# Attention: both score products of a half step placed behind the maxima unit on TensorE

**Profile.** How to read it: one execution, slowest core, us unless ns; L and a number is a source line. 1 busy time by engine, 2 the same in 40 slices (tenths; PEclk the granted TensorE clock), 3 DMA queues, 4 the chain that set the end, 5 groups by cost and what they waited for, 6 DMA issues and landing times.

```text
span 3307.1 us, 74850 instructions
## 1 busy us (share of the span) xinstructions
PE 3187.4 (96%) x29379; PEld 1101.2 (33%) x29379; DVE 2777.6 (84%) x2999; ACT 2591.3 (78%) x5025; POOL 697.7 (21%) x903
## 2 busy tenths in 40 slices
PE   7999999997999999999999999999999999999997
PEld 3555555551222222222222222222222222222222
DVE  5555555559999999999999999999999999999992
ACT  2443444335989898989899999999998989898986
POOL 3544454440020202020101111110102020202012
PEclk9999999997999999999999999999999999999999
DMA  3223222331232222323242322222233222232311
GB/s 95 86 82 89 76 82 86 88 93 30 72 73 82 67 85 60 95 54 96 53 106 58 99 78 68 78 70 79 70 87 67 86 62 85 60 95 53 103 56 65
DMA packets 323493, 253.64 MB, mean 77 GB/s; under 512 B 126848, under 2 KB 283776, under 8 KB 323200
## 3 DMA queue, kind: packets, MB, share of 16 engines
q1 hardware_dynamic: 323200, 249.56, 27.7%
HBM read 155.06 MB, written 93.32 MB: 75 GB/s over the span
## 4 chain that ended last, share of the span: by engine, by line
PE 59%; ACT 15%; issue 2%; DMA 0%; POOL 0%; ACTq 0%; DVE 0%; POOLq 0%; SPq 0%
PE psum L911 29%; PE psum L898 16%; ACT probs L1005 13%; PE psum L123 10%; PE psum L930 4%; ACT o_sum L980 2%; PE psum L921 1%; DMA inv_wide<-inverses 0%; ACTq L1004 0%; DMA inverses<-inv_b 0%; POOL y_b L1070 0%; DMA wo<-w_o 0%; DVE minus_max L152 0%; POOL o_norm_t L1063 0%; POOL y_b L1072 0%
## 5 line engine op out<-in xcount | busy, mean ns | idle before, releaser
L152 DVE TENSOR_REDUCE minus_max<-psum 128x1 f32<-128x1024 f32 x2048 | 2351.6, 1216 | 143.7 <-PE psum L123 116.1
L1005 ACT ACTIVATE probs<-psum 128x512 f32<-128x512 f32 x4096 | 2194.0, 597 | 193.4 <-PE psum L898 121.9
L911 PE MATMUL psum<-probs,v_ones 128*32 128x256 f32 x16384 | 1309.2, 391 | 50.3 <-ACT o_sum L980 50.3
L898 PE MATMUL psum<-q_stack,k_stack 50*128 50x512 f16 x4096 | 1249.7, 383 | 4.9 <-DMA wo<-w_o 4.8
L123 PE MATMUL psum<-k_stack,q_stack 48*128 48x512 f16 x4096 | 1224.4, 385 | 15.7 <-DVE minus_max L152 14.5
L911 PEld LDWEIGHTS psum<-probs,v_ones 128*32 128x32 f32 x16384 | 326.5, 108 | 849.1 <-issue 428.2
L898 PEld LDWEIGHTS psum<-q_stack,k_stack 50*128 50x128 f16 x4096 | 251.8, 93 | 866.9 <-ACT probs L1005 739.4
L1054 POOL CAST max_parts<-max_turned 16x128 f16<-16x128 f32 x127 | 35.5, 280 | 1645.1 <-ACT max_turned L989 1645.1
L442 DVE SCALAR_TENSOR_TENSOR h_t<-psum,silu_gate 128x512 f32<-128x512 f32 x192 | 132.8, 692 | 224.0 <-ACT silu_gate L673 224.0
L564 PE MATMUL psum<-xn_high,w_half 128*128 128x512 f16 x768 | 292.3, 381 | 8.8 <-issue 8.8
L564 PE MATMUL psum<-xn_low,w_half 128*128 128x512 f16 x768 | 292.1, 380 | 0.0
(11 more groups left out here) (76 smaller groups left out, 1469.7 us busy)
## 6 DMA issues: line engine op xcount, KB each, us to landing
q_stack<-q_parts SPq DMA_DIRECT2D x768, 64.0 KB, 2.6
outputs<-o_sum SPq DMA_DIRECT2D x128, 256.0 KB, 2.0
x_t<-x SPq DMA_DIRECT2D x32, 512.0 KB, 4.4
q_parts<-parts SPq DMA_DIRECT2D x64, 256.0 KB, 2.1
gate_rows<-gate_t SPq DMA_DIRECT2D x32, 512.0 KB, 3.2
x_b<-x SPq DMA_DIRECT2D x16, 1024.0 KB, 7.7
gate_b<-gate_rows SPq DMA_DIRECT2D x16, 1024.0 KB, 10.4
o_b<-outputs SPq DMA_DIRECT2D x64, 256.0 KB
```

Of the source, the lines that this page charges most:

```text
L152: self.nc.vector.tensor_reduce(self.minus_max[:, half, unit:unit + 1], self.psum[:, bank:bank + 2].rearrange("p a n -> p (a n)"), AX.X, AL ...
L898: pe.matmul(psum[:, use % S_BANKS], maxima.k_stack[rows, g, kt * P:(kt + 1) * P], maxima.q_stack[rows, g, half, HEAD_AT[j]], start=True, s ...
L911: ins = pe.matmul(psum[32 * j:32 * j + 32, O_BANK, queries], maxima.v_ones[:, g, kt], probs[:, kt % NR, HEAD_AT[j], queries], start=(kt == ...
L1005: nc.scalar.activation(probs[:, kt % NR, j], psum[:, use % S_BANKS], ACT.Exp, scale=SCORE_SCALE).then_inc(s_read, 1)
```

**Starting point.**

| | before |
|---|---|
| median of 3 runs | 3310.27 us (3307.39 to 3311.2) |
| profiled execution, its time / its span | 3308.9 us / 3307.1 us |
| PE busy | 3187.4 us (96%) |
| DVE busy | 2777.6 us (84%) |
| ACT busy | 2591.3 us (78%) |
| chain that ended last | PE 59%, ACT 15% |
| granted TensorE clock | 0.99 |
| DVE reductions of maxima (L152) | 2048, mean 1216 ns |
| ACT exponentials (L1005) | 4096, mean 597 ns |
| PE score products (L898) | 4096, mean 383 ns |
| PE maxima products (L123) | 4096, mean 385 ns |
| PE weighted values (L911) | 16384, mean 391 ns |

**Task.**

```python
xn = layernorm(x)
q = (xn @ Wq).reshape(B, T, 16, 16)              # 16 heads of 16
k = (xn @ Wk).reshape(B, T, 4, 16)               # 4 groups, each shared by 4 heads
v = (xn @ Wv).reshape(B, T, 4, 16)
scores = einsum('bqhd,bkhd->bhqk', q, repeat(k)) * 0.25
s = (einsum('bhqk,bkhd->bqhd', softmax(scores), repeat(v))).reshape(B, T, 256) @ Wo
g = silu(ffn(xn, w_gate, w_up, w_down))          # gated FFN, hidden 768
out = x + s * g
```

**Modification.** In each half step the unit of maxima is issued ahead of the first of the two scores instead of between them. The weighted values stay behind the second score.

```diff
                     for j in range(PER_GROUP):
-                        scores(b, s, j)
                         if j % 2 == 0 and has_maxima(b, hs):
                             use = max_use(b, s, j // 2)
                             maxima.max_scores(pe, next_g, half, 2 * kt + j // 2, use, use)
+                        scores(b, s, j)
                         if j == 1:
                             late_values(b, s, 0)
```

**Predicted.** TensorE, ScalarE and VectorE all run nearly full in attention, and the later score delays the output copy on the chain; 25 us of copy waits plus perhaps 5 us: 3310 + 30 = 3340 us, range 3314 to 3372.

**Effect.** New time over old: 1.0244, so slower.

The changed kernel takes 3390.46 us (3388.59 to 3392.17) against 3310.73 us: ratio 1.0244, 95% interval [1.0232, 1.0256], 79.7 us slower. The profiled execution took 3389.03 us with a span of 3387.2 us; the granted clock is 0.99, as before. The forecast was slower, but by 30 us, and the measured time lies above its range.

What follows compares the result with a forecast made beforehand.

Steps and rivals of the forecast that it cites:

- TensorE's own period stays the same: In attention's half steps, TensorE's period, taken as 1.13 us, stays within about 0.01 us: same four products, still two pairs.
- the exponentials start 0.2 us later: In attention, the first score comes 0.24 us later; ScalarE, waiting for just this score, starts its exponential later and can't recover.
- the wait for the copy grows by 0.2 us once a step, 25 us in all: At the copy of the outputs, TensorE's 126 waits, 49.6 us in all, each grow by about 0.2 us: 25 us.
- half steps and bank together add "perhaps 5 us": Some nanoseconds more in each of 2048 half steps, and a score bank free just in time, add perhaps 5 us.
- The other side: VectorE's slack, ScalarE's backlog hide the later score; half the 49.6 us copy waits goes: 3290 us; faster by over 0.2%: 0.09.

**Why the prediction was right in direction and wrong in size.**

**The main cause.** The change starts both scores of a half step together; before, the second started 0.23 us after the first. The scores share three banks, so in a plain half step (one without turned maxima, copy or projection) the second score needs the bank that the exponential of the first score of the half step before frees. In the old order those 0.23 us were the margin. In the changed kernel it is 0.47 us from the start of a pair of scores to its first exponential, the exponential takes 0.60 us, and the next weight load follows 0.06 us after its end: 1.13 us, while TensorE alone would come back after 1.11 us. So TensorE is held a little in about half of its half steps. Behind the turned maxima, which take one of the three banks, it is held by 0.22 us, and ahead of each projection of finished outputs with Wo, which takes one too, by 0.18 us. The number that shows it: moving the scores behind the maxima costs 79.7 us with three banks, and 19.2 us (3316.95 against 3297.72 us) when the scores have a fourth bank, made free by leaving half of the maxima products unread (the kernel before took 3309.79 us in the same series). About 60 us of the 80 are the bank; the rest is the wait for the copy of the outputs.

**That TensorE's own period stays the same**: right for its own work. In the order maxima upper, score lower, maxima lower, score upper, which has the same pattern of row halves as the change but keeps the first score in the first pair, the kernel took 3312.92 us against 3309.79 us, ratio 1.0009 [0.9999, 1.0018]. And with four banks for the scores the changed order has half steps of 1.11 us throughout. With three banks the half steps did grow, to 1.13 us in about half of the plain places, but by waiting for a bank. The prediction took the period of before, 1.13 us, from the half step behind the turned maxima; the plain ones were 1.11 us.

The Trainium skill, page "TensorE: Matmul & The Clock Gate", section "The mechanism", says in its list of what overlaps that a weight load overlaps a running matmul only when the two use different row groups; ahead of that it also lets loads into the background weight buffer be pulled ahead. In that run, with the first score back in the first pair, the load for the second product on the lower rows starts at 1511.89, 0.01 us after the first product there (1511.88), and the half step stays at 1.10 us. By these records the overlap is there on the same rows too, which goes with the page's second case and not with the "only" of its list; the measurement decides.

**That the exponentials start 0.2 us later**: right. After a projection ScalarE idles 0.80 us for the next score (it starts at 1620.06) instead of 0.58 us before (1594.71), and ahead of the turn it idles 0.37 us for the score, where the old order shows no listed idle time.

**That the wait for the copy grows by 0.2 us once a step, 25 us in all**: right as a term. It went from 49.6 to 71.4 us, and with four banks, where nothing else was left, from 51.3 to 76.4 us. There the time grew by 19.2 us.

**That half steps and bank together add "perhaps 5 us"**: this is the step that failed. The prediction saw that a bank of scores "now comes free just in time" and priced it at next to nothing, when the bank was the larger part, about 60 us. Three places were not worked through; their sizes are estimates from the starts of the weighted values. In plain half steps the loop of 1.13 us against TensorE's 1.11 us left no margin: 15 us in all. Behind the turned maxima the second score waits for an exponential one score nearer: 24 us. A projection waits for the exponential of its slot's second score, and starts 0.48 us behind that score instead of 0.31 us: 21 us. With the 22 us at the copy these make 82 us, against 79.7 us measured. When both scores were put first and both maxima products last, so that no score was placed later than before but the two started together, the kernel took 3344.95 us, 35 us more. There the turned maxima cost 23 us and the plain half steps 12 us, without any lateness at the copy; the projections cost only 2 us. So it takes the later start of the scores as well to hold the projections.

**The other side: that VectorE's earlier maxima and ScalarE's backlog would pay for it**: did not happen. (Half of the 49.6 us of waits would have given 3285 us, not 3290.) Two products of maxima start together and end 0.22 us sooner, yet VectorE's idle time ahead of its reductions rose from 143.7 to 211.5 us: TensorE's whole loop had become longer, and VectorE waits for it.

**What to carry to other kernels.**

When producers and consumers share a ring of few buffers, the order inside one period is part of the ring's depth: write down for each producer which release it waits for, and add up start to consumer's start, consumer's duration and release, against the period. A margin that comes out at zero is not free; price it at the places where something else takes a slot of the ring.

When two matmuls overlap, such a wait is no idle time of the matmuls. Look for it in the time between the starts of the same instruction in successive periods, before against after. The waits of the weight loads show the single case (0.35 us for the second score behind the turned maxima), but their sum misleads: loads of scores that waited for exponentials add up to 739 us in the kernel before, where they cost next to nothing, and to 55 us in the slower one, both over the whole span.

**What the runs showed of the hardware.**

Weights for a second product on the same 64 rows were loaded within 0.01 us of the start of the first, and the order upper, lower, lower, upper was as fast as lower, upper, lower, upper (1.10 and 1.11 us for a half step). VectorE's reduction of one bank read twice took 1216 ns, as did that of two neighbouring banks. A fourth bank alone was worth 12 us to the old order (0.9963 [0.9949, 0.9977]), although there the list of TensorE's waits shows hardly any wait for a bank. By the distances between the weighted values some 8 of these 12 us lie in one slot of each batch, which holds both the turned maxima and a projection: 2.71 us with three banks, 2.18 us with four.
